# Writing out ten hardware loops of a two-layer transformer kernel

## The chip, the core and the metric

The kernel runs on one core of a Trainium2 chip. Five engines work side by side: TensorE (PE, with its weight loads shown apart as PEld), VectorE (DVE), ScalarE (ACT), GpSimd (POOL) and SyncE (SP), which issues the DMAs. Each has its own instruction stream, and they meet by semaphores. The metric is the device time of one execution in microseconds; it is lower for a better kernel.

## What is computed

Two layers over `x` (4 batches, 256 rows, 256 features) and a context (4 batches, 64 rows). Layer 0 is a cross attention with 16 heads and a feed-forward with ternary weights; layer 1 is an attention over context and own rows (16 query heads of 128, 4 key/value heads, normalised and rotated), then an attention over the own rows (16 heads of 128, rotated, causal) followed by a mixture of experts. The part that the change touches is layer 1's two attentions. Cut down, with the helpers' names as in the reference:

```python
# layer 1, first attention: 16 query heads, 4 kv heads, head size 128
q, k, v = heads(h @ wq), heads(h @ wk), heads(h @ wv)      # own rows
kc, vc  = heads(ctx @ wk_ctx), heads(ctx @ wv_ctx)         # context rows
q, k    = rope(rms_norm(q)), rope(rms_norm(k))             # kc: rms_norm alone
probs   = softmax(q @ [kc, k].T / sqrt(128) + causal)
x       = x + (probs @ [vc, v]) @ wo
# layer 1, second attention, then the experts
q, k, v = rope(h @ wq + bq), rope(h @ wk + bk), h @ wv + bv
probs   = softmax(where(causal, q @ k.T / sqrt(128), min))
h       = inner + (probs @ v) @ wo + bo
x       = x + moe(h)
```

## The kernel before

Five parts run one after the other, each a block of five engine streams with a barrier behind it: `layer0_attention`, `layer0_ffn`, `layer1_ctx_attention`, `layer1_attention`, `layer1_moe`. All float32 products are made of three float16 products (`PASSES`): each operand is split into a high part, which ScalarE copies out, and a low part, which VectorE makes by subtracting. So an operand goes from PSUM to ScalarE to VectorE before TensorE can use it.

The two attention parts have the same shape. The work is cut into N = 16 groups (`n`: batch `n // 4`, group of four heads `n % 4`), and each group into four slots (`j`), one head each. A function `slots(n, first, last)` on every engine writes down what it does in the four slots, in a software pipeline: in slot j the head j is being attended while head j+1 is scored, head j+2 is turned, and the projections of group n+1 are made. The order is written by hand, and each step waits on semaphores with counts that follow from `n` and `j`.

Group 0 and group 15 are plain Python code: their `n` is a Python number, so that every address and count in them is a constant. Groups 1 to 14 are one body in a loop that the hardware runs (`Fori`), where `n` is a register.
In `layer1_ctx_attention` the names that matter are these. On PE: `score` (L901, L905), `prob_turn` (L920), `kv_project` (L855, 18 matmuls with two computed addresses each, in slots 0 and 1), `q_turn` (L886), `out_project` (L945), `q_project` (L874), `attend` (L932). On ACT: `exponent` (L1041), `q_hi` (L1033), `k_squares` (L999), `prob_norm` (L1049), `out_hi` (L1072). On DVE: `row_max` (L1178 and the small product L1182, `exp_bias`), `prob_lo` (L1199), `q_lo` (L1171), `q_rope` (L1165, L1166), `row_inv` (L1189, L1192), `out_lo` (L1205), `k_rows` (L1144, L1148). On POOL: `k_inv` (L1270, L1272), `rope_sum` (L1291), `q_inv` (L1277, L1279), `residual` (L1298), and `split_piece` (L1314, L1317), which cuts a loaded weight piece for the next part into its high and low halves.

In `layer1_attention`, on PE: `prob_turn` (L1476), `score` (L1464), `turn` (L1454), `out_project` (L1502), `attend` (L1488), `project` (L1427), `v_project` (L1440); on DVE `rope_sin` (L1651); on POOL `rope_cos` (L1766), `rope_sum` (L1773) and `split_piece` (L1791, L1792, L1795).

Of the kernel before, what the change touches and what calls it, by code (L numbers as in the profile page):

```python
# [774 lines left out]
def layer1_ctx_attention(nc, m):  # L775
# [40 lines left out]
    N = B * G  # L816
# [3 lines left out]
    with nc.Block() as block:  # L820

        @block.sync
        def _(sp):
            for i, k in enumerate(("L1_xattn_q_norm_w", "L1_xattn_k_norm_w")):
                sp.dma_start(norm_w[:, i], m.io[k].partition_broadcast(P)).then_inc(s_nw, 16)

            def load(n):
                for i, k in enumerate(("wq", "wk", "wv")):
                    sp.dma_start(m.piece[:, i].rearrange("p (c d) -> p c d", c=C),
                                 wf[k][:, :, bass.ds(n * HD, HD)]).then_inc(s["load"], 16)  # L830
                sp.dma_start(m.piece[:, 3], wf_o[:, n]).then_inc(s["load"], 16)

            load(0)
            with sp.Fori(1, N) as n:
                sp.wait_ge(s["wlo"], 4 * n)
                load(n)
# [3 lines left out]
        def _(pe):  # L840
# [142 lines left out]
            slots(0, True, False)  # L983
            with pe.Fori(1, N - 1) as n:
                slots(n, False, False)
# [5 lines left out]
        def _(act):  # L991
# [125 lines left out]
            slots(0, True, False)  # L1117
            with act.Fori(1, N - 1) as n:
                slots(n, False, False)
# [5 lines left out]
        def _(dve):  # L1125
# [131 lines left out]
            slots(0, True, False)  # L1257
            with dve.Fori(1, N - 1) as n:
                slots(n, False, False)
# [7 lines left out]
        def _(pool):  # L1267
# [77 lines left out]
            slots(0, True, False)  # L1345
            with pool.Fori(1, N - 1) as n:
                slots(n, False, False)
# [4 lines left out]
def layer1_attention(nc, m):  # L1352
# [27 lines left out]
    N = B * G  # L1380
# [6 lines left out]
    with nc.Block() as block:  # L1387

        @block.sync
        def _(sp):  # L1390
# [12 lines left out]
            load(0)  # L1403
            with sp.Fori(1, N) as n:
                sp.wait_ge(s["wlo"], 2 * n)
                load(n)
# [12 lines left out]
        def _(pe):  # L1419
# [116 lines left out]
            slots(0, True, False)  # L1536
            with pe.Fori(1, N - 1) as n:
                slots(n, False, False)
# [5 lines left out]
        def _(act):  # L1544
# [73 lines left out]
            slots(0, True, False)  # L1618
            with act.Fori(1, N - 1) as n:
                slots(n, False, False)  # L1620
# [5 lines left out]
        def _(dve):  # L1626
# [124 lines left out]
            slots(0, True, False)  # L1751
            with dve.Fori(1, N - 1) as n:
                slots(n, False, False)
# [7 lines left out]
        def _(pool):  # L1761
# [64 lines left out]
            slots(0, True, False)  # L1826
            with pool.Fori(1, N - 1) as n:
                slots(n, False, False)
# [226 lines left out]
```

## Time and profile before

| what | value |
|---|---|
| median of 3 runs | 828.64 us (827.91 to 828.77) |
| the profiled execution | 828.12 us |
| its span, first to last instruction | 826.0 us |
| `layer1_ctx_attention`, loop of groups 1 to 14 | 108.1 to 404.6 us |
| `layer1_attention`, loop of groups 1 to 14 | 473.6 to 732.7 us |
| TensorE clock granted in both loops | full (1.00) |

The profile gives each engine's busy time, the instructions in order of time (start, duration, line, names, how many were merged, and in brackets how long the engine stood idle before and who released it), and the same grouped by line.
### The profile page before, as it was taken

Reading aid. Unit: us, or ns where it says so; the run is one execution under the profiler, and the core shown is the slowest. Engines: PE = TensorE matmul, PEld = TensorE weight load, DVE = VectorE, ACT = ScalarE, POOL = GpSimd, SP = SyncE. Lnnn points to the kernel's source line nnn. Section 1 sums busy time; section 2 is a strip of 40 time slices with the busy share of each in tenths; the row PEclk is TensorE's granted clock in tenths of the full one; section 3 lists DMA queues with packets and bytes.
Section 4 is the critical chain, followed back from the end, with each engine's and each line's share of the span. In section 5 each row is a group of like instructions: output and inputs, shape, how many; then the busy total and the mean of one; then the engine's idle time right before and its main releaser. Section 6 shows DMA issues by size and latency. Waiting matters only on the chain. (4 is left out here: it accounts for less than half of the span.)

```text
span 826.0 us, 25060 instructions
## 1 busy us (share of the span) xinstructions
PE 710.7 (86%) x6965; PEld 580.1 (70%) x6965; DVE 665.5 (81%) x1891; ACT 575.9 (70%) x1719; POOL 536.0 (65%) x672
## 2 busy tenths in 40 slices
PE   3545899999999999999846999999999999984787
PEld 2424677777777777777734788888888888873455
DVE  5987788888888888888868788888888888876687
ACT  6942688877777777887743777777777777773623
POOL 2662566666666776676664777778877777773223
PEclk9655999999999999999987999999999999996889
DMA  9301000000000000000013000000000000000000
GB/s 317 107 0 33 2 27 26 25 25 25 25 25 25 25 25 25 25 25 25 26 27 89 8 8 6 6 6 8 11 6 6 6 6 6 6 8 25 1 26 27
DMA packets 32430, 23.53 MB, mean 28 GB/s; under 512 B 6801, under 2 KB 30481, under 8 KB 31889
## 3 DMA queue, kind: packets, MB, share of 16 engines
q1 hardware_dynamic: 32400, 23.17, 9.5%
q8 instruction: 15, 0.25, 0.1%
q14 instruction: 15, 0.11, 0.0%
HBM read 22.11 MB, written 1.05 MB: 28 GB/s over the span
## 5 line engine op out<-in xcount | busy, mean ns | idle before, releaser
L1773 POOL TENSOR_TENSOR rope_a<-rope_a,rope_b 128x512 f32<-128x512 f32 x64 | 81.4, 1272 | 43.1 <-DVE rope_b L1651 43.0
L1427 PE MATMUL ps<-w_fqkv,hT 128*128 (+1 forms) x768 | 97.1, 276 | 1.5 <-DVE hT L247 1.5
L1766 POOL TENSOR_TENSOR rope_a<-qk_raw,tab_cos 128x512 f32<-128x512 f32 x64 | 82.3, 1285 | 24.7 <-DVE qk_raw L1635 24.2
L1041 ACT ACTIVATE prob<-ps,exp_bias,small 128x192 f32<-128x192 f32 (+1 forms) x128 | 71.2, 560 | 19.8 <-DVE exp_bias L1182 18.1
L1427 PEld LDWEIGHTS ps<-w_fqkv,hT 128*128 (+1 forms) x768 | 72.6, 99 | 12.1 <-DVE hT L247 1.9
L1291 POOL TENSOR_TENSOR rope_b<-rope_b 128x256 f32<-128x256 f32 x64 | 46.7, 729 | 50.0 <-DVE rope_b L1166 50.0
L1563 ACT ACTIVATE prob<-prob,neg_max 128x128 f32<-128x128 f32 (+1 forms) x128 | 57.4, 449 | 24.8 <-DVE neg_max L1668 22.9
L932 PE MATMUL ps<-probT,vpair 128*128 128x128 f16 (+1 forms) x768 | 64.0, 233 | 11.7 <-DVE probT L1199 10.3
L932 PEld LDWEIGHTS ps<-probT,vpair 128*128 (+1 forms) x768 | 52.7, 98 | 20.2 <-DVE probT L1199 17.9
L905 PE MATMUL ps<-kT,qkT 128*128 (+2 forms) x576 | 63.2, 238 | 0.0
L1556 ACT ACTIVATE qkT<-ps 128x512 f16<-128x512 f32 x64 | 38.3, 598 | 30.6 <-PE ps L1454 30.6
L945 PE MATMUL ps<-w_xo,oT 128*128 (+1 forms) x384 | 53.4, 274 | 2.0 <-DVE oT L1205 0.9
L874 PE MATMUL ps<-w_xq_moe,hT 128*128 (+1 forms) x768 | 55.1, 221 | 0.0
L1502 PE MATMUL ps<-w_fo,oT 128*128 (+1 forms) x384 | 53.7, 277 | 1.1 <-DVE oT L1688 1.1
L1440 PE MATMUL ps<-w_fqkv,hT 128*128 (+1 forms) x384 | 53.7, 277 | 0.0
L1682 DVE TENSOR_TENSOR probT<-ps,probT 128x384 f16<-128x384 f32 x64 | 35.4, 553 | 21.6 <-ACT probT L1579 21.6
L1572 ACT ACTIVATE prob<-prob,inv_sum 128x128 f32<-128x128 f32 (+1 forms) x128 | 51.4, 449 | 0.8 <-DVE inv_sum L1677 0.8
L874 PEld LDWEIGHTS ps<-w_xq_moe,hT 128*128 (+1 forms) x768 | 48.8, 99 | 1.4
L1635 DVE SCALAR_TENSOR_TENSOR qk_raw<-w_xkv,ps 128x512 f32<-128x512 f32 x64 | 43.7, 682 | 7.2 <-issue 5.1
L1178 DVE TENSOR_REDUCE neg_max<-ps 128x1 f32<-128x192 f32 (+1 forms) x128 | 47.9, 416 | 1.8 <-PE ps L905 0.6
L1279 POOL TENSOR_TENSOR small<-small,neg_half 128x2 f32<-128x2 f32 x64 | 45.3, 708 | 5.0
L1049 ACT ACTIVATE prob<-prob,inv_sum 128x192 f32<-128x192 f32 x64 | 29.1, 455 | 26.5 <-DVE inv_sum L1189 26.3
(233 smaller groups left out, 2193.0 us busy)
## 6 DMA issues: line engine op xcount, KB each, us to landing
w_fo<-in_L_xattn_wq SPq DMA_DIRECT2D x2, 1024.0 KB, 10.1
w_fo<-in_L_xattn_wo SPq DMA_DIRECT2D x2, 1024.0 KB, 5.3
piece<-in_L_ffn_wq SPq DMA_DIRECT2D x16, 128.0 KB, 2.1
piece<-in_L_ffn_wk SPq DMA_DIRECT2D x16, 128.0 KB, 2.2
piece<-in_L_ffn_wv SPq DMA_DIRECT2D x16, 128.0 KB, 2.3
piece<-in_L_ffn_wo SPq DMA_DIRECT2D x16, 128.0 KB, 2.3
piece<-in_L_ffn_we SPq DMA_DIRECT2D x32, 64.0 KB, 1.8
x<-in_x SPq DMA_DIRECT2D x2, 512.0 KB, 6.5
```

The lines of the kernel that those rows point to most:

```text
L874: last = nc.tensor.matmul(q_rows[j % 2][:, P * t:P * t + P], hT[:, a, c, bass.ds(b * S + t * P, P)], m.w_xq[:, w, c, bass.ds(h * HD, HD)], ...
L905: last = nc.tensor.matmul(bank(2, at, at + width), m.qkT[:, j % 2, a, P * t:P * t + P], m.kT[:, n % 2, w, k0:k0 + width], start=False, sto ...
L932: last = nc.tensor.matmul(ps_o[:, o0:o0 + w_], m.vpair[:, n % 2, a, t], m.probT[:, j % 2, w, p0:p0 + w_], start=(t == 2 and i == 0), stop= ...
L945: last = nc.tensor.matmul(bank(5, 256 * t, 256 * t + 256), m.oT[:, j % 2, a, P * t:P * t + P], m.w_xo[:, w, h], start=(j == 0 and i == 0 a ...
L1041: nc.scalar.activation(m.prob[:, j % 2, a0:a1], bank(2, a0, a1), ACT.Exp, bias=m.exp_bias[:, j % 2, t:t + 1], scale=rq[:, j, t:t + 1], acc ...
L1427: last = nc.tensor.matmul(bank(j % 2, 256 * t, 256 * t + 256), hT[:, a, c, bass.ds(b * S + t * P, P)], m.w_fqkv[:, w, c, 0:2, bass.ds(h * ...
L1440: last = nc.tensor.matmul(bank(2, 256 * t, 256 * t + 256), hT[:, a, c, bass.ds(b * S + t * P, P)], m.w_fqkv[:, w, c, 2, bass.ds(h * HD, 2 ...
L1502: last = nc.tensor.matmul(bank(6, 256 * t, 256 * t + 256), m.oT[:, j % 2, a, P * t:P * t + P], m.w_fo[:, w, h], start=(j == 0 and i == 0 a ...
L1563: nc.scalar.activation(m.prob[:, j % 2, a0:a1], m.prob[:, j % 2, a0:a1], ACT.Exp, scale=-1.0, bias=m.neg_max[:, j % 2, t:t + 1], accum_out ...
L1572: nc.scalar.activation(m.prob[:, j % 2, a0:a1], m.prob[:, j % 2, a0:a1], ACT.Copy, scale=m.inv_sum[:, j % 2, t:t + 1]).then_inc(s["norm"], 1)
L1766: nc.gpsimd.tensor_tensor(m.rope_a[:, j % 2], qk_raw[j % 2], m.tab_cos[:].rearrange("p t k d -> p t (k d)"), ALU.mult).then_inc(s["ra"], 1)
L1773: nc.gpsimd.tensor_tensor(m.rope_a[:, j % 2], m.rope_a[:, j % 2], m.rope_b[:, j % 2], ALU.add).then_inc(s["rope"], 1)
```

## The change

Ten `with engine.Fori(a, b) as n:` lines become `for n in range(a, b):`, one on each of the five engines in each of the two attention parts. The bodies are as they were. Python now writes them out 14 times (15 on SyncE), with a constant for every address and every awaited count. The trips, the order of the work, the buffers and the semaphores stay.

```diff
@@ layer1_ctx_attention, SyncE
             load(0)
-            with sp.Fori(1, N) as n:
+            for n in range(1, N):
                 sp.wait_ge(s["wlo"], 4 * n)
                 load(n)
@@ layer1_ctx_attention, TensorE
             slots(0, True, False)
-            with pe.Fori(1, N - 1) as n:
+            for n in range(1, N - 1):
                 slots(n, False, False)
             slots(N - 1, False, True)
...
```

The other eight are the same edit: `act.Fori`, `dve.Fori` and `pool.Fori` in `layer1_ctx_attention`, and all five in `layer1_attention`. TensorE's stream grows from 555 rows to 1658 in the listing used here.

On TensorE, this is slot 0 of a loop group before, from `prob_turn` (L920) over `kv_project` (L855) on; the rows "ISA" and "REGISTER_ALU" are sequencer instructions.

```order
L920 MATMUL ps<-const,prob 128x128 x4
L75 REGISTER_ALU
L855 ISA x2
L855 MATMUL ps<-w_xkv,ctxT 128x128
L855 ISA
L855 MATMUL ps<-w_xkv,ctxT 128x128
L855 ISA
L855 MATMUL ps<-w_xkv,ctxT 128x128
L855 ISA
L855 MATMUL ps<-w_xkv,ctxT 128x128
L855 ISA
```

And the same place in the changed kernel:

```order
L920 MATMUL ps<-const,prob 128x128 x4
L855 MATMUL ps<-w_xkv,ctxT 128x128 x6
L855 MATMUL ps<-w_xkv,hT 128x128 x12
L886 MATMUL ps<-const,rope_b 128x128 x2
L945 MATMUL ps<-w_xo,oT 128x256 x6
```

Nothing between the matmuls is left, and their order is the same.

On GpSimd, slot 0 of a loop group before, from `k_inv` to `split_piece`:

```order
L1270 TENSOR_TENSOR small<-small 128x3
L1272 TENSOR_TENSOR small<-small,neg_half 128x3
L1289 ISA
L1291 TENSOR_TENSOR rope_b<-rope_b 128x256
L1277 TENSOR_TENSOR small<-small 128x2
L1279 TENSOR_TENSOR small<-small,neg_half 128x2
L1304 ISA
L1314 TENSOR_TENSOR xn<-piece,ws_row 128x256
L1315 REGISTER_ALU
L1317 ISA
L1317 TENSOR_TENSOR w_fqkv<-xn,w_fqkv 128x2x128
```

And in the changed kernel:

```order
L1270 TENSOR_TENSOR small<-small 128x3
L1272 TENSOR_TENSOR small<-small,neg_half 128x3
L1291 TENSOR_TENSOR rope_b<-rope_b 128x256
L1277 TENSOR_TENSOR small<-small 128x2
L1279 TENSOR_TENSOR small<-small,neg_half 128x2
L1314 TENSOR_TENSOR xn<-piece,ws_row 128x256
L1317 TENSOR_TENSOR w_fqkv<-xn,w_fqkv 128x2x128
```

The two sequencer rows between L1314 and L1317 are gone, and no operation has changed its place.

## Rows read from the trace of the kernel before

**Rows 1.** Windows: a stretch, its length, each engine's busy us, clock, DMA, GB/s

```profile
89.82:108.85 19.03, 17.51 (x222) 14.94 (x223) 16.52 (x51) 15.41 (x60) 10.62 (x18) 1.00 0.01 2
129.90:404.60 274.70, 261.58 (x2944) 215.67 (x2942) 232.56 (x688) 219.79 (x818) 192.05 (x312) 1.00 0.09 25
```

**Rows 2.** TensorE's sequencer at the loops' ends: ns min/median/max, first and last start

```profile
L984 PEldq COMPARE_BRANCH  x14: 76/208/230, 129.2 to 404.6; - x14
L1537 PEldq COMPARE_BRANCH  x14: 76/208/217, 492.4 to 732.7; - x14
```

**Rows 3.** One line: the register instructions of `kv_project`, L855

```profile
L855 PEldq FUSED_REGOPS  x350: 46/46/172, 110.0 to 393.7; - x175
```

**Rows 4.** Timeline of PE, `kv_project` in group 0 and in a loop group

```profile
91.03 0.50 PE L855 MATMUL ps<-w_xkv,ctxT 128*128 128x128 f16 x6
...
92.03 0.39 PE L886 MATMUL ps<-const,rope_b 128*128 128x128 f32 x2
...
237.40 0.72 PE L855 MATMUL ps<-w_xkv,ctxT 128*128 x6
...
239.47 0.41 PE L886 MATMUL ps<-const,rope_b 128*128 128x128 f32 x2
```

**Rows 5.** Timeline of DVE, group 0 and the start of group 1

```profile
90.79 0.76 DVE L1178 TENSOR_REDUCE neg_max<-ps 128x1 f32<-128x192 f32 x2 [0.44 <-PE ps L905]
...
93.29 0.42 DVE L1171 TENSOR_TENSOR qkT<-ps,qkT 128x256 f16<-128x256 f32 x1 [0.74 <-ACT qkT L1033]
...
95.24 0.43 DVE L1205 TENSOR_TENSOR oT<-ps,oT 128x256 f16<-128x256 f32 x1 [0.20 <-ACT oT L1072]
...
97.65 0.16 DVE L1182 TENSOR_TENSOR exp_bias<-neg_max,small 128x2 f32<-128x2 f32 x1
...
110.15 0.74 DVE L1178 TENSOR_REDUCE neg_max<-ps 128x1 f32<-128x192 f32 x2
```

**Rows 6.** Timeline of DVE, the same places in a loop group

```profile
237.32 0.76 DVE L1178 TENSOR_REDUCE neg_max<-ps 128x1 f32<-128x192 f32 x2
238.11 0.35 DVE L1182 TENSOR_TENSOR exp_bias<-neg_max,small 128x2 f32<-128x2 f32 x1
...
240.34 0.42 DVE L1171 TENSOR_TENSOR qkT<-ps,qkT 128x256 f16<-128x256 f32 x1 [1.27 <-ACT qkT L1033]
...
242.67 0.42 DVE L1205 TENSOR_TENSOR oT<-ps,oT 128x256 f16<-128x256 f32 x1 [0.58 <-ACT oT L1072]
...
245.08 0.56 DVE L1182 TENSOR_TENSOR exp_bias<-neg_max,small 128x2 f32<-128x2 f32 x1
```

**Rows 7.** Timeline of ACT in the same loop group

```profile
239.92 0.39 ACT L1033 ACTIVATE qkT<-ps 128x256 f16<-128x256 f32 x1 [0.22 <-PE ps L886]
...
242.25 0.39 ACT L1072 ACTIVATE oT<-ps 128x256 f16<-128x256 f32 x1 [0.26 <-PE ps L932]
```

**Rows 8.** Timeline of POOL, `split_piece` in group 0 and in the loop group

```profile
96.86 0.73 POOL L1314 TENSOR_TENSOR xn<-piece,ws_row 128x256 f32<-128x256 f32 x1
97.66 0.69 POOL L1317 TENSOR_TENSOR w_fqkv<-xn,w_fqkv 128x256 f16<-128x256 f32 x1
...
244.95 0.67 POOL L1317 TENSOR_TENSOR w_fqkv<-xn,w_fqkv 128x256 f32 x1 [0.21 <-POOL xn L1314]
```

**Rows 9.** Timeline of PE in `layer1_attention`, group 0 and a loop group

```profile
466.42 0.52 PE L1476 MATMUL ps<-const,prob 128*128 128x128 f32 x3
...
471.14 0.55 PE L1476 MATMUL ps<-const,prob 128*128 128x128 f32 x3
...
605.16 0.52 PE L1476 MATMUL ps<-const,prob 128*128 128x128 f32 x3
...
609.98 0.55 PE L1476 MATMUL ps<-const,prob 128*128 128x128 f32 x3
```

**Rows 10.** Timeline of DVE, `rope_sin` in group 1 of `layer1_attention`

```profile
478.73 0.93 DVE L1651 TENSOR_TENSOR rope_b<-qk_raw,tab_sin 128x512 f32<-128x512 f32 x1
```

**Rows 11.** DMA queues, window 89 to 109 us: packets, MB, share of 16 engines

```profile
q8 instruction: 2, 0.03, 0.7%
```

**Rows 12.** DMA queues, window 130 to 404 us: the only queue with packets

```profile
q1 hardware_dynamic: 12480, 6.82, 8.8%
```

More of the change, by code:

```diff
@@ L1117, in _ @@
             slots(0, True, False)
-            with act.Fori(1, N - 1) as n:
+            for n in range(1, N - 1):
                 slots(n, False, False)
@@ L1257, in _ @@
             slots(0, True, False)
-            with dve.Fori(1, N - 1) as n:
+            for n in range(1, N - 1):
                 slots(n, False, False)
@@ L1345, in _ @@
             slots(0, True, False)
-            with pool.Fori(1, N - 1) as n:
+            for n in range(1, N - 1):
                 slots(n, False, False)
@@ L1403, in _ @@
             load(0)
-            with sp.Fori(1, N) as n:
+            for n in range(1, N):
                 sp.wait_ge(s["wlo"], 2 * n)
@@ L1536, in _ @@
             slots(0, True, False)
-            with pe.Fori(1, N - 1) as n:
+            for n in range(1, N - 1):
                 slots(n, False, False)
@@ L1618, in _ @@
             slots(0, True, False)
-            with act.Fori(1, N - 1) as n:
+            for n in range(1, N - 1):
                 slots(n, False, False)
@@ L1751, in _ @@
             slots(0, True, False)
-            with dve.Fori(1, N - 1) as n:
+            for n in range(1, N - 1):
                 slots(n, False, False)
@@ L1826, in _ @@
             slots(0, True, False)
-            with pool.Fori(1, N - 1) as n:
+            for n in range(1, N - 1):
                 slots(n, False, False)
```

## The prediction

> **What bounds the kernel now.** I read the share of busy time by stretch first. In the first loop PE is busy for 261.6 of 274.7 us and DVE for 232.6 [rows 1], so PE looks like the bound. That reading is wrong in part, and the way to see it is that the profile holds the experiment already: group 0 of each attention is the same body with constants. Its stretch, on the same work less the last head's `out_project`, is 19.03 us long with PE busy for 17.51 [rows 1], while a turn of the loop takes (404.6 - 129.2) / 13 = 21.18 us [rows 2]. The loop of the second attention turns in (732.7 - 492.4) / 13 = 18.48 us [rows 2]. So I went through one turn of each loop beside group 0, engine by engine, in the timeline, and asked of each difference whether a constant would remove it and who waits for it.
>
> **The first attention, TensorE's part.** `kv_project` has 18 matmuls. In group 0 they take 92.03 - 91.03 = 1.00 us, 56 ns each; in the loop 239.47 - 237.40 = 2.07 us, 115 ns each [rows 4], because 350 / 14 = 25 register instructions of 46 ns stand in L855 in each turn [rows 3], most of them one by one between these matmuls. The write-out takes away 1.07 us of TensorE's time in slot 0, and some tenths more at the other projections and at the branch (208 ns [rows 2]). That is not the gain: TensorE has slack in the other slots. It counts where somebody waits for what stands behind it. Two waits do. ACT's `q_hi` stands idle for 0.22 us for `q_turn` (L886), right behind `kv_project`, and `out_hi` for 0.26 us for `attend` (L932), later in the slot [rows 7]. DVE waits for both of these, 1.27 and 0.58 us, against 0.74 and 0.20 in group 0 [rows 5, 6].
>
> I measure what goes on DVE, since its chain sets the turn: from `row_max` to `q_lo` it is 93.29 - 90.79 = 2.50 us in group 0 and 240.34 - 237.32 = 3.02 in the loop, 0.52 more. Of this, 0.19 is the small product L1182, which takes 0.35 us there and 0.16 elsewhere (a GpSimd matter, next paragraph), and 0.33 is the late `q_turn`. From `q_lo` to `out_lo` it is 1.95 us against 2.33, so 0.38 for the late `attend`. Together **0.71 us a turn** goes, and after it PE is early at both places: `q_turn` comes 1.07 us earlier and the need moves by 0.33 and 0.71 only. What is late next is ACT's own work, as in group 0.
>
> **The first attention, the port between VectorE and GpSimd.** L1182 reads two operands from SBUF and takes 0.16 us in group 0's slot 1, and 0.56 us in the loop [rows 5, 6]. There it runs from 245.08 to 245.64, and GpSimd's L1317 from 244.95 to 245.62 [rows 8]: it ends with it, as if it could not begin before. In group 0 DVE came at 97.65 and L1317 only at 97.66. Here the trace agrees with the Trainium skill, "SBUF — State Buffer", section "SBUF: two separate sides", by which a VectorE instruction with two SBUF inputs and a GpSimd instruction that reads SBUF exclude each other, and the issue order decides who waits. What matters for the sum is the order after the change. L1317 starts 0.07 us behind the end of L1314 in group 0 and 0.21 in the loop [rows 8], since two register instructions stand between; that gap shrinks, and GpSimd's chain in this slot hangs on ACT's `k_squares`, which move with `q_hi`. In the written-out groups the geometry should be that of group 0, where DVE won by 0.01 us. If DVE wins, the turn loses a further 245.64 - 245.08 - 0.16 = 0.40 us, 1.11 in all. If it loses, it waits for an L1317 that itself ends earlier by the 0.33 us of `q_hi` and the two gaps of 0.13 us (this 0.13 twice is an estimate: 0.21 less about 0.08 on POOL, and 0.39 less about 0.26 between `q_hi` and the squares on ACT): 0.59 us a turn. I take six wins in ten, near the tie: 0.6 x 1.11 + 0.4 x 0.59 = 0.90 us a turn, **14 x 0.90 = 12.6 us**, with the ends 8.3 and 15.5.
>
> The full difference to group 0 is larger: DVE's `row_max` comes again after 110.15 - 90.79 = 19.36 us [rows 5], 1.82 us less than a turn. The rest of 1.82, some 0.7 us, I leave in place: group 0 has no `residual` on GpSimd and no `k_inv` before its slot 0, so L1314 and L1317 don't meet L1182 in the slots where a steady turn has them together (0.35 us for L1182 in slot 0 [rows 6] is one of these). Constants don't remove that.
>
> **The second attention.** The projections here have 256 columns, TensorE's register instructions are hidden almost everywhere, and PE is nearly gapless. A slot with `v_lo` in it takes 609.98 - 605.16 = 4.82 us from one `prob_turn` to the next in the loop and 471.14 - 466.42 = 4.72 in group 0 [rows 9]. There are two such slots a turn, so 0.1 to 0.2 us a turn, 14 x 0.18 = 2.5 us at best. Against it stands the port again: in group 1 `rope_sin` met GpSimd and took 0.93 us [rows 10], where nearly all others take 0.68. GpSimd's `split_piece` moves forward with its register instructions gone, toward `rope_sin`, and a meeting in each turn would cost 14 x 0.25 = 3.5 us. Between -2.5 and +1 I take a gain of **1.0 us**.
>
> **The rest.** The branches of ACT, DVE and POOL, the counts computed for their waits and SyncE's address arithmetic go too; these lie ahead of instructions that wait anyway, and where one doesn't it is in the differences above. Groups 0 and 15, the other three parts and the barriers have the same instructions as before: nothing. The loads of the pieces are triggered by GpSimd's last split and would be wanted some 0.3 us earlier against their issue; ACT has nearly a microsecond of idle behind that place in slot 1, so a short wait there costs nothing.
>
> What is added is code. A written-out stream has to be fetched. In the loop's 274 us no instruction packet moved [rows 12]: the bodies stay on the engines, and nothing is refetched at the branch. In the 20 us of group 0, which is straight code, 2 packets came on TensorE's instruction queue, 0.7% of 16 engines' time, so 0.007 x 16 x 20 / 2 = 1.1 us each [rows 11], and every gap of PE there was ended by a semaphore. Cost 0.
>
> The Trainium skill has two rules that bear on this. "Advanced Engine Details and Errata", "Sequencer and Instruction Queues", gives TensorE a queue of 64 instructions, by which the register instructions would run ahead unseen and the term of 0.71 us a turn would be nil; the 115 ns for each matmul against 56 speak against it at this place. "Runtime: NRT & Kernel Launch", "Instruction fetch mechanics", has straight code streamed in 16 KB blocks, mostly hidden, which agrees with the packets of group 0.
>
> **Sum.** The profiled execution took 828.12 us (its span 826.0, and 2.1 around it); the median of the runs is 828.64, 0.5 above. 828.12 - 12.6 - 1.0 = **814.5 us**, 13.6 us less, or 1.6%.
>
> **Rivals.**
> 1. *The port decides for GpSimd* in every turn of both loops: 8.3 gained in the first, 1 lost in the second, about 821 us. For it: a margin of 0.01 us in group 0. Against: DVE won there.
> 2. *Group 0's pace everywhere*: DVE wins, and the meetings in the other slots dissolve too, as the engines find another phase: 14 x 1.82 + 2.5 = 28 us at most, 800 us; half of the remaining 0.7 us a turn would give 805. Against it: GpSimd has `residual` in every turn, and 192 of 274.7 us of work.
> 3. *Hidden anyway*: DVE's own work and its hand-overs with ACT close the gap as soon as PE is early. DVE is busy for 232.6 / 274.7 of a turn, 17.9 us of 21.18 [rows 1], and group 0 went faster, which speaks against it; 827 to 830 us.
> 4. *Slower, by code fetch.* At group 0's rate, 2 packets in 20 us, the two written-out stretches (some 540 us) need 54 packets for TensorE. If each held the engine up for the 1.1 us that it takes [rows 11], this is 59 us lost, less 13.6: 874 us. It decides from 13.6 / 54 = 0.25 us a packet. For it: nothing in the trace has run this way for long. Against it: the packets of group 0, at the same rate of work, without a hole in PE.
>
> **How the numbers follow.** The forecast, 808 to 819 us: 0.55. Rival 1, 819 to 824: 0.17. Rival 2, below 808: 0.14. Rival 3: 0.07. Rival 4: 0.05. That the loops stay in some other form, and nothing changes: 0.02, since no register instruction is left in TensorE's stream. The range of 8 in 10 is 805 to 823. A measurement of this kernel can tell about 0.2%, 1.7 us, from no change. Faster: 0.55 + 0.17 + 0.14 and a little of rival 3, 0.88; the same 0.06, slower 0.06.
>
> **What would show it.** In the new profile a turn of the first attention should be near 20.3 us and `kv_project` 1.00 us in each; DVE's waits for `q_hi` and `out_hi` in slot 0 should be near 0.9 and 0.2 us; L1182 of slot 1 should take 0.16 us in some groups and more in others, and 0.35 to 0.55 in the other slots. The second attention should turn in 18.4 us. Instruction packets should run through both stages and no engine should stand at "issue" for them. I would be wrong if PE stands still where a block ends, if L1182 of slot 1 is long everywhere, or if `rope_sin` has grown to 0.9 us.

## The result, and the profile after

| | before | after |
|---|---|---|
| median | 828.27 us (827.12 to 828.77, 4 runs) | 821.38 us (820.28 to 821.93, 4 runs) |
| profiled execution, its span | 828.12, 826.0 us | 821.87, 820.0 us |
| instructions in the profile | 25060 | 21155 |
| code packets, TensorE's queue (q8) and the others' (q14) | 15 and 15 | 58 and 48 |

The ratio is 0.9912 [0.9893, 0.9931]: 6.9 us gained by the medians, about half of what was forecast. Traces and timelines here come from one execution of each kernel; medians and ratios come from all its runs.

To see where the gain sits, I set the starts of the same instruction side by side: `q_lo` (L1171) in the first attention, `prob_turn` (L1476) in the second.

| first slot with it, in | before | after | earlier by |
|---|---|---|---|
| first attention, group 0 | 93.29 | 92.88 | 0.4 |
| group 1 | 113.52 | 112.57 | 1.0 |
| group 15 | 409.48 | 401.28 | 8.2 |
| the last `q_lo` | 414.34 | 407.23 | 7.1 |
| second attention, group 1 | 475.57 | 470.29 | 5.3 |
| group 15 | 734.52 | 726.49 | 8.0 |
| end of the span | 826.0 | 820.0 | 6.0 |

Three things are to be read from it. The first attention gains 7.2 us in 14 turns; its steady turn takes 20.56 us (before 21.18), but three turns are longer (20.95, 20.77, 20.78). The second attention gains 2.7, as its turn falls from 18.48 to 18.29. And 2.9 us are lost between the two, of which 1.1 in the last group's own slots. The 2 us lost behind group 15 of the second attention are not the change's doing: over the same stretch e6 and e10 below, whose second attention and experts are those of the kernel before, took 93.9 and 93.3 us, the kernel before 91.5 and the changed one 93.5. The granted TensorE clock was at its lower level (1.2 GHz) there for 30.8 us in the kernel before, and for 34.1 to 34.3 in the other three.

**What came as the steps said.** Timeline of PE, a steady group, `kv_project` and `q_turn`:

```profile
295.65 0.50 PE L855 MATMUL ps<-w_xkv,ctxT 128*128 128x128 f16 x6
...
296.65 0.39 PE L886 MATMUL ps<-const,rope_b 128*128 128x128 f32 x2
```

`kv_project` takes 296.65 - 295.65 = 1.00 us, where it took 2.07 [rows 4]. Timeline of DVE from the same place on:

```profile
295.63 0.74 DVE L1178 TENSOR_REDUCE neg_max<-ps 128x1 f32<-128x192 f32 x2
296.40 0.55 DVE L1182 TENSOR_TENSOR exp_bias<-neg_max,small 128x2 f32<-128x2 f32 x1
...
298.49 0.42 DVE L1171 TENSOR_TENSOR qkT<-ps,qkT 128x256 f16<-128x256 f32 x1 [0.94 <-ACT qkT L1033]
...
300.44 0.42 DVE L1205 TENSOR_TENSOR oT<-ps,oT 128x256 f16<-128x256 f32 x1 [0.20 <-ACT oT L1072]
...
302.85 0.68 DVE L1182 TENSOR_TENSOR exp_bias<-neg_max,small 128x2 f32<-128x2 f32 x1
```

The waits for `q_hi` and `out_hi` are 0.94 and 0.20 (before 1.27 and 0.58 [rows 6]). ACT's side of it, its waits for `q_turn`, is gone.

**What came otherwise: the port.** The two L1182 above take 0.55 and 0.68 us, where before they took 0.35 and 0.56 [rows 6]. POOL at the second of them:

```profile
302.04 0.72 POOL L1314 TENSOR_TENSOR xn<-piece,ws_row 128x256 f32<-128x256 f32 x1
302.85 0.67 POOL L1317 TENSOR_TENSOR w_fqkv<-xn,w_fqkv 128x256 f16<-128x256 f32 x1
```

L1317 starts in the same hundredth as DVE's product, and the product ends with it. Of the 14 written-out groups, L1182 of slot 1 took 0.16 us in one; in the steady ones it met L1317, in three early ones L1314. Over the whole stage (ns: least, median, most), before and after:

```profile
L1182 DVE TENSOR_TENSOR exp_bias<-neg_max,small x64: 160/461/567, 88.2 to 417.2; 128x2 f32<-128x2 f32 x64
```

```profile
L1182 DVE TENSOR_TENSOR exp_bias<-neg_max,small x64: 160/541/680, 87.8 to 411.3; 128x2 f32<-128x2 f32 x64
```

Slot by slot a steady turn is, from `row_max` to `q_lo`, from there to `out_lo`, and to the next `row_max`:

| us | slot 0 | slot 1 | slot 2 | slot 3 | sum |
|---|---|---|---|---|---|
| before | 3.02, 2.34, 1.63 | 1.86, 2.24, 1.36 | 1.76, 2.33, 0.34 | 1.85, 1.94, 0.53 | 21.20 |
| after | 2.86, 1.95, 1.63 | 1.98, 2.22, 1.31 | 1.82, 2.33, 0.34 | 1.84, 1.93, 0.34 | 20.55 |

The -0.39 behind `q_lo` in slot 0 is the forecast's 0.38 in full. The step ahead of it lost 0.16, where the forecast counted 0.33: the wait gave its 0.33 back, but L1182 grew by 0.20. From `row_max` to `q_lo` slot 1 is 0.12 longer than before, and that is L1182 too. And 0.19 went at slot 3's end, which I had not listed. It belongs to VectorE's own loop, as e4 below shows: there TensorE's loop alone is written out, and 0.53 us still lie between `out_lo` of slot 3 and the next `row_max`, with VectorE's branch in them. It also explains the 0.20 of slot 0. In the kernel before, the product L1182 starts at 238.11 and ends at 238.46, with GpSimd's L1314 (237.72 to 238.45). In the changed kernel it starts at 292.29, earlier against L1314, and again ends with it:

```profile
292.08 0.73 POOL L1314 TENSOR_TENSOR xn<-piece,ws_row 128x256 f32<-128x256 f32 x1
292.29 0.54 DVE L1182 TENSOR_TENSOR exp_bias<-neg_max,small 128x2 f32<-128x2 f32 x1
```

What VectorE gains at the end of slot 3 it waits for in slot 0. In e4 neither happens, and its turn is that of e1, 20.05 us. DVE there, from `out_lo` of slot 3 on:

```profile
253.41 0.42 DVE L1205 TENSOR_TENSOR oT<-ps,oT 128x256 f16<-128x256 f32 x1 [0.20 <-ACT oT L1072]
253.93 0.76 DVE L1178 TENSOR_REDUCE neg_max<-ps 128x1 f32<-128x192 f32 x2
254.72 0.35 DVE L1182 TENSOR_TENSOR exp_bias<-neg_max,small 128x2 f32<-128x2 f32 x1
```

**What came otherwise: the loads.** Timeline of ACT, two `w_fqkv` copies (L1066) of a loaded `wo` piece:

```profile
178.91 0.42 ACT L1066 ACTIVATE w_fqkv<-piece 128x256 f16<-128x256 f32 x1 [1.31 <-DMA piece<-in_L_ffn_wo]
...
405.69 0.42 ACT L1066 ACTIVATE w_fqkv<-piece 128x256 f16<-128x256 f32 x1 [2.01 <-DMA piece<-in_L_ffn_wo]
```

The waits of the first attention, grouped (total us, times, longest), before:

```profile
ACT w_fqkv L1066 <- DMA piece<-in_L_ffn_wo: 1.3, 2, 0.9
```

and after:

```profile
ACT w_fqkv L1066 <- DMA piece<-in_L_ffn_wo: 8.0, 8, 2.0
POOL xn L1314 <- DMA piece<-in_L_ffn_wo: 4.4, 5, 1.6
```

A `wo` piece lands 2.4 us after its issue by the median. Those issued at 175.34, 196.11 and 401.93 took 3.55, 3.56 and 3.74. The first two lie in the turns of 20.77 and 20.78 us, and the last ends in the stretch where 2.9 us were lost. In the slowest turn, 20.95, the `wo` load took only 2.4 us, but it was issued 1.4 us late: SyncE's issue of the `wk` piece took 1.84 us, where others take 0.47.

```profile
153.36 1.84 SPq L829 DMA_DIRECT2D piece<-in_L_ffn_wk  x1
...
174.31 0.47 SPq L829 DMA_DIRECT2D piece<-in_L_ffn_wk  x1
```

A packet of TensorE's code ran from 153.47 to 154.81, inside that issue. DMA queues in a window round the first of them (packets, MB, share; for the issue: KB, us to landing):

```profile
q8 instruction: 1, 0.02, 2.0%
...
piece<-in_L_ffn_wo SPq DMA_DIRECT2D x1, 128.0 KB, 3.5
```

and round one with a packet of the other code queue:

```profile
q14 instruction: 1, 0.01, 0.9%
...
piece<-in_L_ffn_wo SPq DMA_DIRECT2D x1, 128.0 KB, 2.4
```

A 16 KB packet of TensorE's code in the load's way goes with a late load, an 8 KB packet of another engine's does not. Over the 13 traces of this study (the stage from 109 us on) it is the same: 19 `wo` loads took over 3.4 us, and a packet of TensorE's code began within 2.2 us of the issue of each. Nine more loads had such a packet and took 1.9 to 3.2 us, eight of them in e2 and e5 below. Of the 167 without one, none took over 2.8 us, with an 8 KB packet or without. And 17 issues of a piece took over 0.7 us, each with a packet of TensorE's in its time. That is a coincidence in time so far; e4 and e8 below are there to test it.

**The clock behind the last late load.** Only 1.1 of the 2.9 us lie in the slots where engines wait for the load of the last group. A further 1.3 come right behind. TensorE in the changed kernel, and in e6, whose last load was later still (3.88 us):

```profile
407.38 1.78 PE L932 MATMUL ps<-probT,vpair 128*128 128x256 f16 x12 [2.73 <-DVE probT L1199]
```

```profile
402.90 1.00 PE L932 MATMUL ps<-probT,vpair 128*128 128x256 f16 x12 [2.87 <-DVE probT L1199]
```

Windows of these two places; the third number from the end is the granted clock:

```profile
406.90:410.20 3.30, 2.82 (x23) 2.42 (x24) 1.89 (x6) 2.21 (x7) 2.39 (x4) 0.50 0.00 0
```

```profile
402.70:407.00 4.30, 3.36 (x39) 2.82 (x40) 3.13 (x10) 3.62 (x12) 3.34 (x5) 1.00 0.00 0
```

In the changed kernel TensorE had no work from 404.65 to 407.38. Within that stretch, at 406.85, the granted clock fell to half (1.2 GHz), and it stayed there until 410.26. From the last `q_lo` to the first matmul of the next part it took 22.96 us, against 21.70 before and 21.68 in e6. So it went in four of the six traces with a late load in the last group (the changed kernel, e9, e1, e4; not e3 and e6), and in none of the seven without one. The late load is thus the likely cause; no run holds the clock fixed. The last 0.5 us of the 2.9 come between there and group 1 of the second attention, and no run places them.

### The profile page after: what moved, and what is told of

Read it like the earlier page. It is cut to its first block and busy times, and to the rows that moved or that the text cites. A ratio compares the mean times of both kernels' runs of the same rounds, so it can differ in the third digit from the quotient of the medians.

```text
span 820.0 us, 21155 instructions
## 1 busy us (share of the span) xinstructions
PE 688.7 (84%) x6965; PEld 566.6 (69%) x6965; DVE 667.9 (81%) x1891; ACT 570.6 (70%) x1719; POOL 526.4 (64%) x672
## 5 line engine op out<-in xcount | busy, mean ns | idle before, releaser
L1427 PE MATMUL ps<-w_fqkv,hT 128*128 128x256 f16 x768 | 95.6, 275 | 1.5 <-DVE hT L247 1.5
L1766 POOL TENSOR_TENSOR rope_a<-qk_raw,tab_cos 128x512 f32<-128x512 f32 x64 | 82.1, 1283 | 11.9 <-DVE qk_raw L1635 11.9
L1427 PEld LDWEIGHTS ps<-w_fqkv,hT 128*128 128x128 f16 x768 | 73.2, 99 | 9.8 <-DVE hT L247 1.9
L932 PEld LDWEIGHTS ps<-probT,vpair 128*128 128x128 f16 x768 | 52.2, 98 | 28.8 <-DVE probT L1199 26.4
L905 PE MATMUL ps<-kT,qkT 128*128 128x128 f16 (+2 forms) x576 | 56.9, 238 | 0.0
L1502 PE MATMUL ps<-w_fo,oT 128*128 128x256 f16 x384 | 54.1, 279 | 1.1 <-DVE oT L1688 1.1
L874 PE MATMUL ps<-w_xq_moe,hT 128*128 128x128 f16 x768 | 53.8, 220 | 0.0
L1440 PE MATMUL ps<-w_fqkv,hT 128*128 128x256 f16 x384 | 53.7, 277 | 0.0
L945 PE MATMUL ps<-w_xo,oT 128*128 128x256 f16 x384 | 52.5, 273 | 1.0 <-DVE oT L1205 0.9
L920 PE MATMUL ps<-const,prob 128*128 128x128 f32 x256 | 40.5, 281 | 11.0 <-ACT prob L1049 10.3
L1314 POOL TENSOR_TENSOR xn<-piece,ws_row 128x256 f32<-128x256 f32 x64 | 46.5, 727 | 4.5 <-DMA piece<-in_L_ffn_wo 4.4
L874 PEld LDWEIGHTS ps<-w_xq_moe,hT 128*128 128x128 f16 x768 | 48.1, 99 | 0.9
```

The source lines that it names most:

```text
L874: last = nc.tensor.matmul(q_rows[j % 2][:, P * t:P * t + P], hT[:, a, c, bass.ds(b * S + t * P, P)], m.w_xq[:, w, c, bass.ds(h * HD, HD)], ...
L905: last = nc.tensor.matmul(bank(2, at, at + width), m.qkT[:, j % 2, a, P * t:P * t + P], m.kT[:, n % 2, w, k0:k0 + width], start=False, sto ...
L932: last = nc.tensor.matmul(ps_o[:, o0:o0 + w_], m.vpair[:, n % 2, a, t], m.probT[:, j % 2, w, p0:p0 + w_], start=(t == 2 and i == 0), stop= ...
L945: last = nc.tensor.matmul(bank(5, 256 * t, 256 * t + 256), m.oT[:, j % 2, a, P * t:P * t + P], m.w_xo[:, w, h], start=(j == 0 and i == 0 a ...
L1427: last = nc.tensor.matmul(bank(j % 2, 256 * t, 256 * t + 256), hT[:, a, c, bass.ds(b * S + t * P, P)], m.w_fqkv[:, w, c, 0:2, bass.ds(h * ...
L1440: last = nc.tensor.matmul(bank(2, 256 * t, 256 * t + 256), hT[:, a, c, bass.ds(b * S + t * P, P)], m.w_fqkv[:, w, c, 2, bass.ds(h * HD, 2 ...
```

## The experiments

Two theories stood at the start. **Port**: the write-out took 0.13 us of gap out between GpSimd's L1314 and L1317, so L1317 now comes level with DVE's product and wins. **Loads**: code packets of TensorE delay the `wo` pieces, and this, not the port, holds back what the forecast misses. The rivals to both were that the write-out's own gain is smaller than thought, and that the second attention's part was.

### One part of the change undone or done alone

**e1**, GpSimd's first loop put back:

```diff
 layer1_ctx_attention, GpSimd, of the changed kernel
-            for n in range(1, N - 1):
+            with pool.Fori(1, N - 1) as n:
```

> The changed kernel, but in the first attention GpSimd keeps its hardware loop, so the 0.13 us of register instructions between L1314 and L1317 are back and everything else is written out. Port theory: in the changed kernel L1182 of slot 1 and GpSimd's L1317 both want to start at 302.85 us and L1182 waits 0.68 us in 13 of 14 groups; with L1317 0.13 us later VectorE comes first, L1182 of slot 1 takes 0.16 us, the turn falls from 20.56 to about 20.1 us, and the kernel gains 14 x 0.5 = 6 to 7 us on the changed kernel, near 815 us, though it has more instructions. Rival (GpSimd's register instructions cost time, or the turn is set by the hand-overs with ScalarE and not by the port): the turn stays at 20.56 or grows, 821 to 823 us.

Measured: 815.31 us (814.64 to 816.14), ratio to before 0.9845 [0.9828, 0.9862]. One engine's loop fewer written out, and the kernel is 6 us faster than the change. The turn is 20.05 us, and L1182 of slot 1 takes 0.16 in all 14 groups. In a steady turn, DVE and POOL at that place:

```profile
279.67 0.16 DVE L1182 TENSOR_TENSOR exp_bias<-neg_max,small 128x2 f32<-128x2 f32 x1
```

```profile
278.85 0.72 POOL L1314 TENSOR_TENSOR xn<-piece,ws_row 128x256 f32<-128x256 f32 x1
279.79 0.67 POOL L1317 TENSOR_TENSOR w_fqkv<-xn,w_fqkv 128x256 f32 x1 [0.21 <-POOL xn L1314]
```

The gap of 0.21 us is back, L1317 comes 0.12 behind the product, and the product wins. From `row_max` to `q_lo` slot 1 takes 1.45 us against 1.98: the lost race costs 0.53 us a turn.

**e6**, the first attention alone written out (its five loops, the second part as before), and **e7**, the second alone:

```diff
 layer1_ctx_attention (e6) or layer1_attention (e7), all five engines, of the kernel before
-            with pe.Fori(1, N - 1) as n:
+            for n in range(1, N - 1):
...
```

> The kernel before with only the first attention's five loops written out. Theory: the second attention's turn falls from 18.48 to 18.29 us by its own write-out alone, so this kernel has 20.56 us turns in the first attention and 18.48 in the second: 821.4 + 14 x 0.19 = 824 us. Rival (the parts are tied by the code stream, so that less code makes the first attention faster too): 821 us or less.

> The kernel before with only the second attention's five loops written out. Theory: its turns take 18.29 us, the first attention's 21.18: 828.1 - 2.7 = 825.5 us (825 to 826.5). The piece loads of this part have microseconds to spare, so code packets can't be seen. Rival (the second attention's gain is eaten by code that has to be fetched): 828 us.

Measured: e7 825.53 (0.997 [0.9953, 0.9986], 10 runs), turn 18.29, so the second attention's part is 2.7 us, as expected. e6 820.03 (0.9908 [0.9886, 0.9931]), 4 us faster than expected. The code of its first attention is that of the changed kernel, yet most turns took 20.06 us, and L1182 of slot 1 took 0.16 us in 10 of 14 groups. Its starts show how near the tie is, DVE in a group that it won:

```profile
360.92 0.16 DVE L1182 TENSOR_TENSOR exp_bias<-neg_max,small 128x2 f32<-128x2 f32 x1
```

POOL's L1317 started at 360.92 too, and took 0.70 in place of 0.67. In a group that DVE lost it started at 279.91 and L1317 at 279.90. So 10 ns one way or the other decide over 0.5 us. All traces of kernels with the single product hold 56 meetings in which it and a GpSimd multiply started within 20 ns of each other. In 38 GpSimd was 5 to 16 ns ahead, and the product took 0.67 to 0.74 us; in 18 VectorE was 1 to 19 ns ahead, and it took 0.16. There is no exception.

**e9**, the changed kernel once more, to learn whether its order is its own or chance.

> The changed kernel itself once more. In its first profile L1182 of slot 1 lost the port in 13 of 14 groups (0.65 to 0.68 us) and the turn was 20.56 us; in e6, whose first attention has the same instructions, VectorE won in 9 of 14. Theory of a tie: the outcome is the execution's or the chip's, not the code's, so this profile may show any mix, and the time follows the count of wins at 0.5 us each: 821 us with none, 815 with all. Rival (the order is fixed by the program): L1182 loses again in 13 of 14, turns of 20.56, 821 us.

Measured: 819.90 (0.9904 [0.9882, 0.9926]). The turn was 20.56 again, L1182 of slot 1 took 0.16 in 2 of 14 groups, both among the first six, and 0.67 to 0.68 in the steady ones. Two executions of the same program gave 1 and 2 wins, one of a program with the same first attention gave 10. e2 below, with other loads, gave none. Once the turns are steady the order repeats, and it belongs more to the program than to the execution; what in e6 sets it otherwise stays open.

**e4**, only TensorE's first loop written out, and **e8**, only the four others of that part:

```diff
 e4: layer1_ctx_attention, TensorE, of the kernel before
-            with pe.Fori(1, N - 1) as n:
+            for n in range(1, N - 1):
 e8: the same line for sp, act, dve and pool, and pe left as it was
```

> The kernel before, with one of the ten loops written out: TensorE's in the first attention. My working: the 0.71 us a turn by which q_hi and out_hi waited for TensorE is all of the sure gain, and it needs TensorE alone. GpSimd keeps its gap between L1314 and L1317, so VectorE should win the port in slot 1 as in e1: a turn of about 20.1 us, 14 x 1.1 = 15 us gained, 813 us. If VectorE loses it, 20.6 to 20.7 and 820 to 821 us. Rival (the other engines' register instructions matter as much as TensorE's): less than half of the changed kernel's gain, 825 to 828 us.

> The kernel before with the first attention's loops written out on all engines but TensorE, the complement of e4. Theory: TensorE's register instructions in kv_project stay, so q_hi and out_hi stay late; only GpSimd's gap between L1314 and L1317 goes, L1317 ends 0.13 us earlier and L1182 of slot 1, which waits for its end, with it: a turn of 21.05 us, 1 to 2 us gained, 826 to 827 us. Rival (the other engines' sequencers hold things up as well): a turn of 20.8 us or less, under 823 us.

Measured: e4 818.91 (0.9888 [0.9852, 0.9924]) with a turn of 20.05 us, e8 824.33 (0.9955 [0.994, 0.997], 10 runs) with 20.91, 2 us better than expected. TensorE's loop alone takes 1.13 us off a turn, which is the forecast's 1.11 with the race won (0.16 in 13 of 14 groups). So all that the first attention's turn can gain from the write-out is in one of its five edits. In e8 ACT still waits 3.4 us for `q_turn` in 14 turns, as before; the 0.27 a turn that it gains come from L1182 in slot 1, 0.25 to 0.30 us in 13 of 14 groups. L1317 starts 0.39 to 0.44 us ahead of the product there, where before it was 0.12 to 0.18: it had moved by twice the 0.13 that I expected.

These two also separate the packets. DMA queues of the first attention, e4:

```profile
q8 instruction: 25, 0.41, 0.6%
```

and e8:

```profile
q14 instruction: 20, 0.16, 0.2%
```

The same `wo` load (issued near 175 us) in e4 and in e8:

```profile
piece<-in_L_ffn_wo SPq DMA_DIRECT2D x1, 128.0 KB, 3.6
```

```profile
piece<-in_L_ffn_wo SPq DMA_DIRECT2D x1, 128.0 KB, 2.3
```

e4, in which only TensorE's code streams, has the late loads (in the first of these turns a late issue, 1.28 us for `wk`): its turns with one took 20.72, 21.34 and 21.34 us, ACT waited 12.3 us for `wo` pieces and POOL 4.8. That is why it came out at 819 and not at the 813 expected. e8, in which all but TensorE's code streams, has none over 2.8 us from group 1 on, and ACT waits 0.6 us. Whether it is the size of TensorE's packets or their queue that matters, no run separates.

### One suspected cost taken away

**e2** issues each piece of the next group as soon as its own buffer has been read, instead of all four behind the last read:

```diff
 layer1_ctx_attention, SyncE, of the changed kernel
-                sp.wait_ge(s["wlo"], 4 * n)
-                load(n)
+                for i, k in enumerate(("wq", "wk", "wv")):
+                    sp.wait_ge(s["wlo"], 4 * n - 3 + i)
+                    sp.dma_start(m.piece[:, i]..., wf[k][:, :, ...]).then_inc(s["load"], 16)
+                sp.wait_ge(s["wlo"], 4 * n)
+                sp.dma_start(m.piece[:, 3], wf_o[:, n]).then_inc(s["load"], 16)
```

> The changed kernel, but in the first attention each of the four piece loads of a group is issued as soon as its own quarter of the buffer is free, instead of all four behind the last. Code-fetch theory: in the changed kernel the last load of four groups landed 3.5 to 3.7 us after its issue instead of 2.2 to 2.4, each time with a 16 KB code packet inside its way, and ScalarE or GpSimd waited for it; three turns took 20.78 to 20.95 us instead of 20.56 and the last group was late. The first three loads now have several us to spare, but the fourth, w_o, still is issued last, so half of the effect is expected to go: 0.5 to 1 us gained, turns of 20.56 us more often. Rival (the late loads cost nothing because ScalarE has slack there): 821 us as the changed kernel, and the 20.8 us turns stay.

Measured: 816.32 (0.9861 [0.9845, 0.9878]), 5.1 us under the changed kernel's median, several times what I expected. No engine waits for a `wo` piece any more, every turn takes 20.56 us, and the last group is not late: from the last `q_lo` to group 1 of the second attention it takes 61.6 us (before 61.2, after 63.1). One load still took over 3.3 us, and nobody waited for it. In the two profiled executions the difference can be placed: 0.8 us in the three slow turns, 1.8 in the last group's slots (5.95 us from slot 0 to slot 1 against 4.13), 1.4 between there and group 1 of the second attention, and 2.0 ahead of group 0's `q_lo` (90.89 against 92.88), where nothing was changed; that start differs by some 3 us among the kernels here (90.9 to 94.1). So the early loads are worth about 4 us, and the rest is start. Not all of the 4 is the packets' doing. Of the 1.4, 1.3 is the clock, which stayed full here. And e10 and e11 below, in which no code streams, differ by these early loads alone: the last group's slots took 5.07 and 3.92 us, 1.15 less, since a load that lands in time is waited for there too (0.9 us by ACT in the kernel before).

**e3** takes the product off the port by writing it as two products of one column with the factor as a scalar operand:

```diff
 layer1_ctx_attention, row_max on VectorE, of the changed kernel
-                nc.vector.tensor_tensor(m.exp_bias[:, j % 2], m.neg_max[:, j % 2], rq[:, j], ALU.mult).then_inc(...)
+                for t in range(2):
+                    last = nc.vector.tensor_scalar(m.exp_bias[:, j % 2, t:t + 1], m.neg_max[:, j % 2, t:t + 1],
+                                                   rq[:, j, t:t + 1], None, ALU.mult)
+                last.then_inc(...)
```

> The changed kernel, but the small product L1182 (exp_bias, two SBUF operands, 128x2) is made by two tensor_scalar instructions of one column, which read one SBUF tensor and take the other operand as a scalar. Port theory: they don't wait for GpSimd. In the changed kernel L1182 costs 22.8 us more over its 64 calls than 64 x 0.16; four times a turn 0.38, 0.51, 0.38 and 0.34 us go, about 1.6 us, and one more instruction of some 0.1 us comes in each: the turn should be near 19.3 to 19.6 us and the kernel near 805 us (801 to 809). Rival (VectorE's chain doesn't set the turn): the excess is gone from VectorE, its waits for ScalarE grow by as much, and the kernel stays at 820 to 822 us.

Measured: 810.09 (0.9786 [0.9763, 0.9809]), turn 19.63 us, 0.93 less than the changed kernel's. The pair takes 0.33 us, where one product alone takes 0.16, which is the shortfall in the turn; and five turns had a load that landed or was issued late (20.01 to 20.53), which took 3.1 us in all. ACT waited 11.9 us for `wo` pieces, against 8.0 in the changed kernel.

**e5** has e2 and e3 together.

> The changed kernel with the one-column products of e3 and the early loads of e2 together. In e3 a turn without a late load took 19.64 us, but five turns took 20.0 to 20.5 (3.1 us in all) and the last group waited for a load that landed 3.5 us after its issue. If those are code packets in the way of loads, all turns are 19.64 now and the hand-over to the next part is as short as in e2: 810 - 3 - 1.5 = 805 to 806 us, the fastest so far. Rival (the slow turns of e3 have another cause, such as TensorE's own code arriving late): they stay, and the kernel is at 809 to 811 us.

Measured: 804.70 (803.49 to 805.82), 0.9717 [0.9697, 0.9738], the best version of the study. All turns of the first attention take 19.62 us. DVE's pair and POOL's multiply, which is the old L1317:

```profile
275.04 0.33 DVE L1187 TENSOR_SCALAR exp_bias<-neg_max,small 128x1 f32<-128x1 f32 x2
```

```profile
275.04 0.67 POOL L1324 TENSOR_TENSOR w_fqkv<-xn,w_fqkv 128x256 f16<-128x256 f32 x1
```

Both start at 275.04, the meeting that the single product lost, and the pair is through in its 0.33 us.

### The same cures on the kernel before

**e10** is e3's edit, and **e11** both edits, on the kernel with its hardware loops. They ask what the write-out is worth once the port and the loads take nothing back.

> The kernel before, all ten loops kept, with the one-column products of e3 in the place of L1182. Port theory: a turn of the loop loses what L1182 waited for (0.39, 0.19, 0.40 and 0.30 us over 0.16) less what the second instruction costs (in e3 some 0.05 to 0.1 us a slot): about 0.95 us, so 20.25 us; the 0.71 us a turn of TensorE's register instructions stays. 828 - 13 = 815 us. Rival (the port only mattered in the written-out kernel): 825 us or more.

> The kernel before with the one-column products and the early loads: e5 without the write-out. The difference to e5 (804.7 us) is what the write-out is worth where neither the port nor a late load can take it back. By my terms 14 x 0.71 + 14 x 0.19 = 12.6 us, so 817 us if the early loads do nothing in a loop, where no code packets run. Rival (the write-out was worth only what it showed, 7 us): 811 to 812 us.

Measured: e10 822.56 (0.9937 [0.9914, 0.9961]) and e11 819.83 (0.9899 [0.9875, 0.9923]), both slower than expected: the turn is 20.65 us, where I expected 20.25. In slots 1 to 3 the step from `row_max` to `q_lo` fell to 1.63 us in each, by 0.23, 0.13 and 0.22, but in slot 0 it stayed at 3.02: there late TensorE sets the time of `q_hi`, and a shorter product only lengthens DVE's wait for it. Slot 0 in e11 and in e5, DVE:

```profile
275.36 0.75 DVE L1182 TENSOR_REDUCE neg_max<-ps 128x1 f32<-128x192 f32 x2
...
278.38 0.42 DVE L1175 TENSOR_TENSOR qkT<-ps,qkT 128x256 f16<-128x256 f32 x1 [1.29 <-ACT qkT L1037]
```

```profile
268.02 0.74 DVE L1182 TENSOR_REDUCE neg_max<-ps 128x1 f32<-128x192 f32 x2
...
270.68 0.42 DVE L1175 TENSOR_TENSOR qkT<-ps,qkT 128x256 f16<-128x256 f32 x1 [0.94 <-ACT qkT L1037]
```

With the port out of the way on both sides, the write-out takes the turn from 20.65 to 19.62: 0.36 from `row_max` to `q_lo` in slot 0, 0.39 to 0.43 from there to `out_lo`, 0.19 ahead of the next slot 0, and 0.05 in slot 1. With the second attention that is 14 x 1.03 + 14 x 0.19 = 17.1 us; the medians of e11 and e5 differ by 15.1, as the first and the last of the 14 turns gain less (0.6), and 1.4 are lost ahead of group 1 and between the two attentions. Without the two cures the same ten edits gave 6.9 us. The missing 8 are what the cures took off the written-out kernel and not off the one with loops: the port and the loads. The early loads alone gave e11 2.7 us over e10, where I had expected nothing; 1.15 of it is the last group's wait, and the rest is not placed.

| us | median | turn | L1182, slot 1 | `wo` loads over 3.3 us |
|---|---|---|---|---|
| before | 828.3 | 21.18 | 0.51 to 0.57, once 0.16 | none |
| after; once more (e9) | 821.4; 819.9 | 20.56 | mostly 0.67 | yes |
| e1, GpSimd's loop kept | 815.3 | 20.05 | 0.16 | yes |
| e2, loads early | 816.3 | 20.56 | 0.68 | one, waited for by none |
| e3, pair of products | 810.1 | 19.63 | not there | yes |
| e4, TensorE's loop only | 818.9 | 20.05 | 0.16 | yes |
| e5 = e2 and e3 | 804.7 | 19.62 | not there | none |
| e6, first attention only | 820.0 | 20.06 | 10 short, 4 long | yes |
| e7, second attention only | 825.5 | 21.16 | 0.50 to 0.56 | none |
| e8, e6 with TensorE's loop kept | 824.3 | 20.91 | 0.25 to 0.30 | none |
| e10, pair of products on before | 822.6 | 20.65 | not there | one, in group 1 |
| e11, both edits on before | 819.8 | 20.65 | not there | none |

## Why the prediction came out as it did

The time, 821.4, lies in the range of 805 to 823, and near its edge; the likeliest case, 808 to 819, did not happen. It is also the number of rival 1, but not for rival 1's reasons: that one counted a loss of 1 us in the second attention, where 2.7 were gained, and nothing for the loads, which took 3.7. Point by point:

1. **TensorE's part, 0.71 us a turn: right, and the working with it.** Waits of 0.94 and 0.20 us, `kv_project` at 1.00, and e4, in which TensorE's loop alone gives 1.13 a turn. e5 against e11 has 0.36 and 0.39 to 0.43 at the two places where the forecast had 0.33 and 0.38. So the register instructions between the matmuls did hold TensorE up at this place; a queue of 64 instructions, as the Trainium skill has it ("Advanced Engine Details and Errata", "Sequencer and Instruction Queues"), did not hide them.
2. **The race for the port, six wins in ten: this is the step that failed.** It was 1 of 14, and 2 of 14 in e9. The mechanism, its place and both prices were right: 0.59 a turn for a lost race against 0.62 measured, 1.11 for a won one against 1.13 in e1 and e4. The odds came from group 0, where DVE led by 0.01 us, and a lead of the size of one digit of the record says nothing of who leads in a steady turn. That the first to start shuts the other out, with 10 ns enough, is what the 56 meetings show, in agreement with the Trainium skill ("SBUF — State Buffer", "SBUF: two separate sides"). The term of 12.6 us should have been 14 x 0.62 = 8.7. Rival 1 had this in the first attention.
3. **L1182 in slot 0, counted as unchanged, and the branch of VectorE's loop, counted as nothing: both mis-sized.** The product went from 0.35 to 0.55 and cost 0.20; the loop's end gave 0.19. The forecast missed both, but its sums of 0.59 and 1.11 do not agree by chance: VectorE comes earlier by the one and waits for GpSimd's L1314 by the other, and e4, which has neither, turns in the same 20.05 us as e1, which has both.
4. **"Code is added: cost 0": wrong.** TensorE itself did not stop at a packet, as the step said and rival 4 denied; but I asked only whether the engine that fetches waits. Loads that meet a packet of TensorE's code are issued or land late, and e4 and e8 show that it is TensorE's packets and not the others' that make `wo` pieces 1.2 us late. The Trainium skill's rule that the fetch of straight code is mostly hidden ("Runtime: NRT & Kernel Launch", "Instruction fetch mechanics") held for the engine and not for the loads beside it.
5. **"A short wait for the loads costs nothing": wrong for the same reason.** The wait was up to 2.0 us, not 0.3, and ACT's idle did not cover it. Points 4 and 5 cost 0.8 us in three turns and up to 2.9 between the two attentions; of these, 1.1 are the wait itself, 1.3 the half clock behind it, and 0.5 are not placed. That TensorE's clock may fall behind a longer wait stood in no term of the sum.
6. **The second attention, 1.0 us: mis-sized. It was 2.7, just past the better end of its bounds, 2.5.** The meeting of `rope_sin` with GpSimd did come, as feared: in the written-out turns 15 of the 57 recorded took 0.82 to 0.88 us (before, the one of rows 10 took over 0.68). It cost nothing, since TensorE sets this turn: I had priced a longer VectorE instruction as if it were on the path, against my own reading that PE is nearly gapless there. Rival 1's other half, the loss of 1 us, is refuted with it.
7. **The remaining 0.7 us a turn "left in place": right.** The change did not touch it; e1 and e3 show that most of it was the port: with the race of slot 1 won the turn is 20.05, and with the product off the port in the other slots too it is 19.63, 0.27 above the 19.36 of group 0, though each pair costs 0.17 more than a product that is alone.

Together: 8.7 and 2.7 gained, 3.7 taken by the loads and the clock behind them, make 7.7. In the two profiled executions the changed kernel was 8.0 ahead at group 15 of the second attention, 6.0 at the end of the span, and 6.9 by the medians. The 2 us between lie where e6 and e10 lost them too, with the code of the kernel before and with 3.3 us more at the lower clock. What stays open is e6: what in it set VectorE 2 to 9 ns ahead in most of its steady turns, where the changed kernel has it 7 to 16 ns behind.

## What to carry to other kernels

Ask of each hardware loop which engine's lateness somebody waits for, and write out that one: here TensorE's loop in the first attention, written out alone, gained at least as much as all ten, and writing out GpSimd's cost 6 us by moving its multiply ahead by 0.13 us in a race for a shared port. Where two instructions start within a few hundredths of each other and one shuts the other out, do not put odds on the race; take the lost case as the forecast, or remove the meeting by another form of the instruction, as e3 does. And code that streams is traffic: look at which loads are issued with the least slack, and issue those earlier before anything is written out.

## What the runs showed of the hardware

- A 128x2 product with two SBUF operands on VectorE, 0.16 us alone, took 0.67 to 0.74 us when a GpSimd multiply of 0.67 to 0.73 us had begun 5 to 16 ns earlier, and 0.16 when VectorE was 1 to 19 ns ahead (56 cases). Two products of one column with the factor as a scalar operand took 0.33 us together and were not held up by the same multiply.
- Register instructions between two GpSimd instructions (a gap of 0.21 us against 0.07) helped the kernel, by keeping that multiply behind the product.
- A 16 KB code packet of TensorE's queue took 0.88 to 1.51 us in the changed kernel, and of 28 `wo` loads with one in their first 2.2 us, 19 landed after 3.4 to 3.9 us instead of 2.4. Other loads were issued late: the issue took up to 1.84 us instead of 0.47. Loads that met an 8 KB packet of the other queue took 2.0 to 2.7 us, as those that met none.
- In a stretch of 2.73 us without work TensorE's granted clock fell to half for 3.4 us, and 12 matmuls of `attend` took 1.78 us instead of 1.00. In e6, after 2.87 us without work at the same place, it kept its full clock, and they took 1.00.
- TensorE itself was not held up by its code in some 540 us of straight code: the second attention's turn was 18.29 us, 0.19 shorter than in the loop. Timeline of PE there, slots of 4.43 and 4.71 us (before 4.82 for the longer one [rows 9]):

```profile
594.05 0.55 PE L1476 MATMUL ps<-const,prob 128*128 128x128 f32 x3
...
598.48 0.52 PE L1476 MATMUL ps<-const,prob 128*128 128x128 f32 x3
603.19 0.55 PE L1476 MATMUL ps<-const,prob 128*128 128x128 f32 x3
```
